# Inverting the blocks of 8 as (1-N)(1+N^2)(1+N^4) in a gated delta-rule kernel

## The diff under test

Level 1 and level 2 of the doubling and the old first level are replaced. With N the strictly triangular part inside a block of 8, VectorE makes N^T, its transpose and 1 - N; TensorE forms N^2 in both orientations in one visit (`squares_of`), N^4 and N^2(1-N) in a second (`fourth_power`), and the product of (1+N^4) with the rest in a third (`inverse_of_8`). The squares are copied by ScalarE in one copy of 512 columns. Two doubling levels (3 and 4) follow as before. GpSimd's two masking operations become one. On ScalarE, the copy for level 3 now stands ahead of `out_squares(kh, c - 1, 1)`. On VectorE, `outputs(kh, c - 1, 1)` stands ahead of the finished blocks of 8. Semaphore counts follow.

```diff
@@ -481,11 +483,15 @@
         rho = [sb(f"rho{p}", [P, 2, B]) for p in range(2)]
         ATP = [sb(f"ATP{p}", [P, 2, B, 2, P]) for p in range(2)]
         ATc = sb("ATc", [P, 2, B, BLK])
-        M = sb("M", [P, LEVELS - 1, 2, B, BLK])
-        Dc = [sb(f"Dc{k}", [P, 2, B, BLK]) for k in range(2)]
-        DTc = [sb(f"DTc{k}", [P, 2, B, BLK]) for k in range(2)]
+        M = sb("M", [P, 2, 2, B, BLK])
+        unit_and_first = sb("unit_and_first", [P, 2, 2, B, BLK])
+        fourth_and_left = sb("fourth_and_left", [P, 2, 2, B, BLK])
+        first = unit_and_first[:, 1, :, :, :]
+        Dc = [sb("Dc0", [P, 2, B, BLK])[:, :, :, :], fourth_and_left[:, 0, :, :, :]]
+        DTc = [sb("DTc0", [P, 2, B, BLK])[:, :, :, :], fourth_and_left[:, 1, :, :, :]]
         Xs = sb("Xs", [P, 2, B, BLK])
         Xs6 = sb("Xs6", [P, 2, B, 2 * BLK])
+        N2 = Xs6[:, :, :, :].rearrange("p v b t -> p (v b t)").rearrange("p (u v b t) -> p u v b t", u=2, v=2, b=B)
         D64 = sb("D64", [P, 2, B, 2 * BLK])
         TT = [sb(f"TT{p}", [P, 2, B, P]) for p in range(2)]
         St = sb("St", [P, 2, B, P])
...
@@ -777,21 +785,48 @@
                     m = pe.matmul(psF[f % 2][:, (b % 2) * 2 * P:(b % 2 + 1) * 2 * P].rearrange("p (u t) -> p u t", u=2), k[:, b, K_, :], k[:, b, :, :], start=True, stop=True)
                 m.then_inc(s["filled"], 1)
 
+            def blocks(c, half, left, right):
+
+                for n in range(2 * B):
+                    v, b = n // B, n % B
+                    for q in range(4):
+                        m = pe.matmul(psI[c % 2][quad(q), 256 * half + n * BLK:256 * half + (n + 1) * BLK], left[quad(q), v, b, :], right[quad(q), v, b, :], start=True, stop=True)
+                return m
+
+            def squares_of(kh, c):
+
+                wait(pe, "dd", kh, c, 1)
+                wait(pe, "tt", kh, c, 1, ago=2)
+                pe.nop(nofuse=True)
+                blocks(c, 0, DTc[0], Dc[0])
+                blocks(c, 1, Dc[0], DTc[0]).then_inc(s["inv_mm"], 1)
+
+            def fourth_power(kh, c):
+
+                wait(pe, "xs", kh, c, 1)
+                pe.nop(nofuse=True)
+                blocks(c, 0, N2[:, 1, :, :, :], N2[:, 0, :, :, :])
+                blocks(c, 1, N2[:, 0, :, :, :], first).then_inc(s["inv_mm"], 1)
+
+            def inverse_of_8(kh, c):
+
+                wait(pe, "dd", kh, c, 2)
+                pe.nop(nofuse=True)
+                blocks(c, 1, DTc[1], Dc[1]).then_inc(s["inv_mm"], 1)
+
             def level_x(kh, c, l):
 
                 wait(pe, "dd", kh, c, l)
-                wait(pe, "masked", kh, c, 1 if l < 3 else 2)
-                if l == 1:
-                    wait(pe, "tt", kh, c, 1, ago=2)
+                wait(pe, "masked", kh, c, 1)
                 pe.nop(nofuse=True)
                 for n in range(2 * B):
                     v, b = n // B, n % B
                     for q in range(4):
-                        m = pe.matmul(psI[c % 2][quad(q), n * BLK:(n + 1) * BLK], M[quad(q), l - 1, v, b, :], Dc[(l - 1) % 2][quad(q), v, b, :], start=True, stop=True)
+                        m = pe.matmul(psI[c % 2][quad(q), n * BLK:(n + 1) * BLK], M[quad(q), l - FIRST_LEVEL, v, b, :], Dc[(l - 1) % 2][quad(q), v, b, :], start=True, stop=True)
                 m.then_inc(s["inv_mm"], 1)
 
             def level_y(kh, c, l):
-                wait(pe, "xs", kh, c, l)
+                wait(pe, "xs", kh, c, l - 1)
                 pe.nop(nofuse=True)
                 for n in range(2 * B):
                     v, b = n // B, n % B
...
@@ -958,22 +993,18 @@
                 project_z(kh, c, (0, 1))
                 solve(kh, c - 1)
                 project(kh, c, 3)
-                level_x(kh, c, 1)
+                squares_of(kh, c)
                 within(kh, c - 1, 0)
-                level_y(kh, c, 1)
+                fourth_power(kh, c)
                 within(kh, c - 1, 1)
                 project(kh, c, 2, (0, 3))
-                level_x(kh, c, 2)
+                inverse_of_8(kh, c)
                 project(kh, c, 2, (3, 6))
                 expert(kh, c, EX_UP)
-                level_y(kh, c, 2)
                 state_update(kh, c - 1)
-                if c == 0:
-                    project_z(kh, c, (2,))
                 level_x(kh, c, 3)
                 expert(kh, c, EX_DOWN)
-                if c != 0:
-                    project_z(kh, c, (2,))
+                project_z(kh, c, (2,))
                 level_y(kh, c, 3)
                 project_z(kh, c, (3,))
                 level_x(kh, c, 4)
...
             def inverse_copy(kh, c, l):
                 if l < 5:
-                    wait(act, "inv_mm", kh, c, 2 * (l - 1) + 1)
+                    wait(act, "inv_mm", kh, c, 2 * (l - FIRST_LEVEL) + 4)
                 else:
                     wait(act, "join_mm", kh, c, 2 * (l - 5) + 1)
...
                 act.activation(dst, src, ACT.Copy).then_inc(s["xs" if l < 5 else "join_xs"], 1)
+
+            def square_copy(kh, c):
+                wait(act, "inv_mm", kh, c, 1)
+                act.activation(N2[:, :, :, :, :].rearrange("p u v b t -> p (u v b t)"), psI[c % 2][:, :], ACT.Copy).then_inc(s["xs"], 1)
 
...
@@ -1211,15 +1246,14 @@
                 squares(kh, c, 1)
                 queries(kh, c - 1, 1)
                 w_copy(kh, c - 1)
-                inverse_copy(kh, c, 1)
+                square_copy(kh, c)
                 silu_z(kh, c, 0)
                 evacuate(kh, c, 3)
                 out_squares(kh, c - 1, 0)
-                inverse_copy(kh, c, 2)
                 evacuate(kh, c, 2)
                 expert(kh, c, EX_UP)
+                inverse_copy(kh, c, 3)
                 out_squares(kh, c - 1, 1)
-                inverse_copy(kh, c, 3)
                 inverse_copy(kh, c, 4)
                 expert(kh, c, EX_DOWN)
                 out_turned(kh, c - 1, 0)
...
-                link(kh, dve.tensor_tensor(heads(Dc[0][:, :, :, :]), heads(ATc[:, :, :, :]), masks[:, 0, :].unsqueeze(1).to_broadcast([P, 2 * B, BLK]), ALU.mult))
-                link(kh, dve.tensor_tensor(heads(DTc[0][:, :, :, :]), identc[:, :].unsqueeze(1).to_broadcast([P, 2 * B, BLK]), heads(Dc[0][:, :, :, :]), ALU.subtract))
-                dve.transpose(heads(Dc[0][:, :, :, :]), heads(DTc[0][:, :, :, :])).then_inc(s["dd"], 1)
+                unit = identc[:, :].unsqueeze(1).to_broadcast([P, 2 * B, BLK])
+                link(kh, dve.tensor_tensor(heads(DTc[0][:, :, :, :]), heads(ATc[:, :, :, :]), masks[:, 0, :].unsqueeze(1).to_broadcast([P, 2 * B, BLK]), ALU.mult))
+                dve.transpose(heads(Dc[0][:, :, :, :]), heads(DTc[0][:, :, :, :]))
+                dve.tensor_tensor(heads(first), unit, heads(DTc[0][:, :, :, :]), ALU.subtract).then_inc(s["dd"], 1)
+
+            def fourth_and_left_out(kh, c):
+
+                wait(dve, "inv_mm", kh, c, 2)
+                wait(dve, "dd", kh, c, 1)
+                flat = lambda ap: ap.rearrange("p u v b t -> p (u v b t)")
+                dve.tensor_tensor(flat(fourth_and_left[:, :, :, :, :]), psI[c % 2][:, :], flat(unit_and_first[:, :, :, :, :]), ALU.add).then_inc(s["dd"], 1)
+
+            def blocks_of_8(kh, c):
+                wait(dve, "inv_mm", kh, c, 3)
+                link(kh, dve.tensor_copy(heads(Dc[0][:, :, :, :]), vb(psI[c % 2][:, 256:512])))
+                dve.transpose(heads(DTc[0][:, :, :, :]), heads(Dc[0][:, :, :, :])).then_inc(s["dd"], 1)
...
             def level(kh, c, l):
                 old, new = Dc[(l - 1) % 2], Dc[l % 2]
-                wait(dve, "inv_mm", kh, c, 2 * (l - 1) + 2)
...
                 if l < 4:
@@ -1465,11 +1512,11 @@
                 residual(kh, c - 1, 1)
                 rows_decay(kh, c)
                 first_level(kh, c)
+                fourth_and_left_out(kh, c)
                 outputs(kh, c - 1, 0)
-                level(kh, c, 1)
                 outputs(kh, c - 1, 1)
+                blocks_of_8(kh, c)
                 conv(kh, c, 3, (0, 1))
-                level(kh, c, 2)
                 row_scales(kh, c)
                 level(kh, c, 3)
                 conv(kh, c, 3, (2,))
...
+            def mask(kh, c):
+
+                wait(pool, "compact", kh, c, 4)
+                wait(pool, "inv_mm", kh, c, 7, ago=1)
+                pool.tensor_tensor(M[:, :, :, :, :].rearrange("p l v b t -> p l (v b) t"), heads(ATc[:, :, :, :]).unsqueeze(1).to_broadcast([P, 2, 2 * B, BLK]),
+                                   masks[:, FIRST_LEVEL:, :].unsqueeze(2).to_broadcast([P, 2, 2 * B, BLK]), ALU.mult).then_inc(s["masked"], 1)
...
-                mask(kh, c, 0)
                 rho_w(kh, c - 1)
-                mask(kh, c, 1)
+                mask(kh, c)
                 gated(kh, c - 1, 0)
                 gated(kh, c - 1, 1)
                 state_decay(kh, c - 1)
...
+    joins[0] = joins[0] | joins[1] | joins[2]
```

More of the change, by code:

```diff
@@ L416 @@
 LEVELS = 5
+FIRST_LEVEL = 3
 BLK = 32
@@ L420 @@
```

(15 more changed lines are left out.)

## The computation

```python
# layer 0: hidden_states (4, 512, 256), 32 value heads, 16 key heads, 128 x 128 state
q, k, v = silu(causal_conv(hidden_states @ w_qkv))      # 4 taps
q, k = l2norm(q) * DK ** -0.5, l2norm(k)                 # each key head serves two value heads
def step(Sm, inp):
    q_, k_, v_, g_, b_ = inp
    Sm = Sm * jnp.exp(g_)[..., None, None]
    kv = jnp.einsum('bhk,bhkv->bhv', k_, Sm)
    delta = (v_ - kv) * b_[..., None]
    Sm = Sm + jnp.einsum('bhk,bhv->bhkv', k_, delta)
    o = jnp.einsum('bhk,bhkv->bhv', q_, Sm)
    return (Sm, o)
_, o = jax.lax.scan(step, S0, (qt, kt, vt, gt, bt))      # o goes back to (B, S, HV, DV)
og = o * silu(z)
on = og * rsqrt(mean(og * og) + EPS) * norm_w
out = on.reshape(B, S, VAL_DIM) @ w_out
# then a mixture of 64 experts, a small attention, and a mixture of 8 experts
```

## The kernel as it stood

| | before |
|---|---|
| time, median of 3 (range) | 3066.56 us (3062.64 to 3068.07) |
| profiled execution, time / span | 3070.64 / 3068.8 us |
| mean granted clock of TensorE | 0.965 |
| PE busy | 2752.2 us, 90% of the span |
| DVE busy | 2376.9 us, 77% |
| ACT busy | 1741.1 us, 57% |
| POOL busy | 1243.0 us, 41% |

### One profiled run, no edit

The page is one execution under the profiler, slowest core; times in us unless marked ns, Lnnn a source line. Parts: engine busy times, 40 slices in busy tenths (PEclk is TensorE's granted clock), DMA queues, the critical chain, the costliest instruction groups (busy, mean ns, idle before and its releaser), DMA issues. The chain is left out here.

```text
span 3068.8 us, 124290 instructions
## 1 busy us (share of the span) xinstructions
PE 2752.2 (90%) x52496; PEld 2285.3 (74%) x52496; DVE 2376.9 (77%) x5135; ACT 1741.1 (57%) x5589; POOL 1243.0 (41%) x1120
## 2 busy tenths in 40 slices
PE   2598889999999999999999999999999999967888
PEld 2477777878787878787888888888878787754555
DVE  7577677777778877877787778787877787748996
ACT  1365566666666666666666666666666666531111
POOL 4477673333334333333333333333324342335620
PEclk7799999999999999999999999999999999988999
DMA  4222111111111111111111111111111111153311
GB/s 171 69 81 62 35 26 40 29 44 31 44 30 44 30 44 31 31 32 41 34 41 34 39 34 41 34 41 34 41 34 41 34 33 33 36 193 97 115 62 42
DMA packets 93113, 153.99 MB, mean 50 GB/s; under 512 B 17127, under 2 KB 60822, under 8 KB 91396
## 3 DMA queue, kind: packets, MB, share of 16 engines
q1 hardware_dynamic: 69779, 112.45, 12.7%
q0 software_dynamic: 12288, 24.19, 2.5%
q10 hardware_dynamic: 10512, 9.57, 0.9%
HBM read 115.18 MB, written 40.37 MB: 51 GB/s over the span
## 5 line engine op out<-in xcount | busy, mean ns | idle before, releaser
L1307 DVE SCALAR_TENSOR_TENSOR p_y<-p_xr,p_cw,p_y 128x512 f32<-128x512 f32 x768 | 657.6, 865 | 42.6 <-ACT p_y L1058 25.9
L742 PE MATMUL p_psF<-xnS,p_w_hl 128*128 128x512 f32 x1536 | 433.4, 418 | 23.3 <-PEq L601 21.1
L1116 ACT ACTIVATE p_Xs<-p_psI 128x256 f32<-128x256 f32 (+1 forms) x386 | 160.6, 416 | 504.8 <-PE p_psI L790 434.9
L1532 POOL TENSOR_TENSOR p_E<-p_E,p_sj 128x512 f32<-128x512 f32 x128 | 131.3, 1047 | 726.3 <-DVE p_sj L1334 726.2
L742 PEld LDWEIGHTS p_psF<-xnS,p_w_hl 128*128 128x128 f32 x1536 | 277.3, 194 | 77.4 <-issue 25.0
L1352 DVE TENSOR_TENSOR p_ATP<-p_psF,p_E 128x512 f32<-128x512 f32 x256 | 167.5, 688 | 179.0 <-PE p_psF L777 147.4
L1540 POOL TENSOR_TENSOR p_M<-p_ATc,p_masks 128x512 f32<-128x512 f32 x128 | 171.7, 1347 | 298.3 <-ACT p_ATc L1096 298.3
L790 PEld LDWEIGHTS p_psI<-p_Dc,p_M 32*32 32x32 f32 x16384 | 171.9, 106 | 119.4 <-issue 110.6
L799 PE MATMUL p_psI<-p_Xs,p_DTc 32*32 32x32 f32 x16384 | 208.5, 195 | 52.7 <-issue 52.0
L799 PEld LDWEIGHTS p_psI<-p_Xs,p_DTc 32*32 32x32 f32 x16384 | 172.9, 106 | 102.9 <-issue 88.1
L757 PE MATMUL p_psF<-p_w_hl,xnS 128*128 128x256 f32 x1536 | 243.1, 301 | 6.9 <-ACT p_usb L1163 4.5
(11 more groups left out here) (341 smaller groups left out, 6465.7 us busy)
## 6 DMA issues: line engine op xcount, KB each, us to landing
p_ab<-decays SPq DMA_DIRECT2D x64, 512.0 KB, 5.5
p_w_raw<-in_w_in SPq DMA_DIRECT2D x17, 768.0 KB
p_wgu<-in_w_gu SPq DMA_DIRECT2D x60, 176.0 KB
expert_out<-p_ye ACTq DMA_DIRECT2D x73, 128.0 KB, 2.1
expert_in<-p_zero SPq DMA_DIRECT2D x16, 512.0 KB, 9.1
p_xe<-expert_in SPq DMA_DIRECT2D x60, 128.0 KB
p_wd<-in_w_down SPq DMA_DIRECT2D x60, 88.0 KB
p_wout<-in_w_out SPq DMA_DIRECT2D x16, 256.0 KB, 2.7
```

The source lines that it names most:

```text
L742: m = pe.matmul(b4(psF[f % 2][:, :]), w_hl[:, wp, kt, ty * P:(ty + 1) * P], xnS[:, xp, kt, :].rearrange("p (b t) -> p b t", b=B)[:, :, c * ...
L1116: act.activation(dst, src, ACT.Copy).then_inc(s["xs" if l < 5 else "join_xs"], 1)
L1307: m = dve.scalar_tensor_tensor(y[:, ty, :, :], xr[:, ty, :, tap:tap + P], cw[:, ty, tap:tap + 1], y[:, ty, :, :], ALU.mult, ALU.add)
```

## Measured

Run time went up by 7.7%.

| | time, median | ratio to the kernel before | 95% interval |
|---|---|---|---|
| before | 3066.42 us (8 runs) | | |
| changed | 3301.88 us (8 runs) | 1.0768 | 1.0751 to 1.0785 |

That is 235 us, or 3.7 us in each of the 64 steps. The profiled execution took 3307.57 us, with a span of 3305.8 us; the mean granted clock of TensorE fell from 0.965 to 0.939.

What follows compares the result with a forecast made beforehand. TensorE was taken as the bound. A step grows by 2.4 us of gap plus 0.3 us of net visits, less 0.6 us of hidden gaps: about 2.1 us, times 64 = 135 us, giving 3200 us, range 3115 to 3265.

Steps and rivals of the forecast that it cites:

- both sources that it named: TensorE's added small products, and ScalarE's reordering ahead of level 4: 0.3 and 2.4 us a step in the sum.
- a fifth set of 32 small products in each step: On TensorE, four sets dropped and five added: about +0.7 to 0.8 us a step, if nothing else moves.
- 0.3 us a step: On TensorE, net visits ahead of the gap between levels 3 and 4: some 0.3 us added to a step.
- ScalarE's order lengthens the way from level 3 to level 4: Level 3's copy before the squares: first visits 6.6 us apart against 4.2, so 2.4 us more a step.
- gaps that the wait hides: Gaps in TensorE's issue that the new wait would cover: some 0.6 us a step taken off.
- the rest called off the path: VectorE and ScalarE lose a little work, said to be off the path; no size given.
- The strongest case for the other side: On TensorE, five sets in three visits cost no more than four in four: about 3045 us; chance of faster 0.06.

## Afterwards

### Why the prediction had the direction and not the size

The forecast was 3200 us, with a range of 3115 to 3265; the kernel took 3301.9 us. It was right that the change makes the kernel slower, and on both sources that it named. It was wrong in the price of each, and two of its errors went opposite ways.

**The main cause, mis-sized: a fifth set of 32 small products in each step, where small products already crowd.** The new scheme needs five sets for the blocks of 8 (two for the squares, two in the fourth power, one for the last product) where the doubling levels needed four. The prediction named one net set at 0.7 to 0.8 us of TensorE's time, and then put 0.3 us a step into its sum, without a reason for the smaller figure. The set's own time measured 0.70 us, and the set cost 1.6 us a step: adding one set to the second visit of level 1, with nothing else changed, made the kernel before 3.5% slower (3159.6 us against 3056.2), and taking the set of N^4 out of the changed kernel, with ScalarE's order as before, took it from 5.25% to 2.0% over the kernel before, some 100 us. About half of that is the products' time. The other half is gaps of up to 2.5 us in the middle of a visit, for which the trace shows no releaser: 71.6 us of them before and 112.9 us with one set more, and in the changed kernel with ScalarE's old order 97.1 us with the set and 46.1 us without. The same number of products put behind the second projection, among products of 512 columns, cost 26 us and left the gaps at 74.3 us. Those products were of constants and not of the inverse's tiles, which that run doesn't separate from the place. So the price depends on what stands around a set, and a sum of mean durations can't show it.

What the gaps are is seen in the traces. One set is 64 matmul records and 64 weight loads, and they pass in 0.68 us. One set more adds 8,191 instructions to the two rows of TensorE together, and the page's instruction queue moves 32 packets more (417 to 449), 256 instructions each. Every one of the 111 gaps of the changed kernel, and 94 of the 96 of the kernel before, ends 2.1 to 3.0 us after such a packet starts, where 14% of all moments lie. Two packets never start less than 3.2 us apart in any run, while the 256 instructions of two sets take 1.4 us: so where sets crowd, the 128 instructions of one take an estimated 1.6 us to arrive (half of 3.2), close to its measured price there, and among long products there is time for them. The page "Runtime: NRT & Kernel Launch" of the Trainium skill (Instruction fetch mechanics) describes the same blocks of 256 instructions; by that rule, the trace agrees. It also says that the fetch is hidden because instructions are dispatched more slowly than it fills; by that, the set would have cost its own time of 45 us, and the measurement of 105 us decides against it for this burst, if the gaps are the fetch. That they are rests on these distances and on the runs that added, removed and moved a set; no run changed the fetch itself.

**Right in its mechanism, and half as dear within the change: ScalarE's order lengthens the way from level 3 to level 4.** The copy of level 3 was put ahead of the squares of the second output half, and the row scales and VectorE's level 3 follow the squares. The prediction gave 6.6 us from level 3's first visit to level 4's and 2.5 us of idle time in it. A step of the changed kernel shows 6.17 us and 2.0 us, and the idle time makes 130.7 us in the whole run. The sum charged 2.4 us a step, 154 us. Exchanging the two calls alone in the kernel before cost 169 us (3225.7 us against 3056.2); putting them back in the changed kernel gained only some 75 us, as its wait for level 3 stays at 75.7 us even with the order put back (22.5 us in the kernel before). That VectorE's later outputs and convolution keep it up is shown in part: 19 us of the wait went when VectorE's list was changed. So the order was charged some 80 us too much, which by luck offset the 80 us that the set was charged too little.

**Missing: the clock behind the wait.** The prediction let TensorE resume at full speed. Behind an idle stretch of 2.0 to 2.7 us the granted clock stood at its lower level for some 3 to 4 us. With the exchanged calls alone, TensorE's busy time grew by 82 us with the same products; in the changed kernel it is 40 us more than with the order put back.

**Wrong: gaps that the wait hides.** The prediction took off 0.6 us a step, 38 us in all, for gaps that the new wait would cover. With the calls exchanged alone that happened (41 us fewer). In the changed kernel the crowded visits stand ahead of the wait, and the gaps grew by 26 us.

**Wrong: the rest called off the path.** VectorE and ScalarE do lose work, but the changed order on VectorE delays the outputs, and behind them GpSimd's gated product, for which TensorE waits 33 us that it didn't wait before. With four sets, ScalarE's order as before and VectorE's list nearer to the old one, that wait fell from 46.5 to 9.4 us, 26 us came back in all, and 36 us over the kernel before stayed.

In ratios the 235 us are: 75 us for ScalarE's order, 100 us for the fifth set, 26 us for VectorE's order, and 36 us not divided further. They were taken off in this order, each with the ones before it gone, and another order would give other shares, as the 169 us of the exchange alone show. Beside the terms of the forecast the set was some 80 us dearer and the order some 80 us cheaper, the 38 us of hidden gaps were not saved, and 26 and 36 us stood at nothing: that makes the 100 us by which the forecast was short. Among what the last 36 us may hold is a part of the diff that no run took back: in the first chunk of each head a projection of z moved from ahead of level 3's first visit to behind it. The strongest case for the other side, that fewer visits and waits would pay for the set, didn't arise: saving a visit saved nothing that a run shows.

### What to carry to other kernels

Where an engine is near full with small products, count instructions as well as microseconds, look whether its gaps end at one distance behind the packets of its instruction queue, and price one more group by a run that doubles a group in place: here the group's own time was 0.70 us a step and its price 1.6 us, and the same group among long products cost 0.4 us. When two calls on a half-idle engine change places, follow what each releases down to the full engine. A wait of 2.0 to 2.7 us in each step on TensorE, as here, is to be charged with the slower clock behind it as well: 82 us of it beside 131 us of wait when the two calls were exchanged alone. Parts of a change need not add up: one and the same exchange of two calls cost 169 us alone and 75 us within the change.

### What the runs showed of the hardware

- A burst of small products stops in mid-visit, with no releaser, for up to 2.5 us. The gaps moved from place to place in the visits; they grew with the number of small products close together (35.2 us at the new visits with four sets, 86.5 us with five) and hardly with one set added among long products (71.6 to 74.3 us).
- These gaps end at nearly the same distance behind the packets of the instruction queue: all 111 in the changed kernel end 2.1 to 3.0 us after the start of a packet of 256 instructions. In the traces of all eight kernels two such packets never start less than 3.2 us apart, while two sets of products, 256 matmuls and weight loads, keep TensorE busy for 1.4 us.
- An idle stretch of 2.0 us (one step of the changed kernel) or 2.7 us (the calls exchanged alone) was followed by a granted clock of 0.50 for some 3 to 4 us before it was 1.00 again. In another step of the changed kernel a wait of 1.51 us was followed by a visit of 0.74 us, and the granted clock stayed at 1.00.
